# A decoder layer on one core: scores and values of two head pairs side by side in TensorE's program, PSUM banks by product

**Profile.** How to read it: one execution, slowest core, us unless ns; L and a number is a source line. 1 busy time by engine, 2 the same in 40 slices (tenths; PEclk the granted TensorE clock), 3 DMA queues, 4 the chain that set the end, 5 groups by cost and what they waited for, 6 DMA issues and landing times.

```text
span 380.6 us, 9125 instructions
## 1 busy us (share of the span) xinstructions
PE 370.4 (97%) x3034; PEld 288.4 (76%) x3034; DVE 318.7 (84%) x769; ACT 258.2 (68%) x808; POOL 175.9 (46%) x202
## 2 busy tenths in 40 slices
PE   7999999999999999999999999999999999999976
PEld 7777877888778877788877878787778877777423
DVE  4998889879898889878988889878887978866894
ACT  4976667766777577766677667756876667825663
POOL 2666445555464546545555445634555544511000
PEclk9999999999999999999999999999999999999998
DMA  7500000001000100001000100010000000000003
GB/s 245 157 16 2 2 0 2 3 1 43 2 3 0 43 0 0 0 0 41 0 0 0 41 0 0 0 28 13 0 0 0 28 2 3 0 2 0 2 0 110
DMA packets 7190, 7.50 MB, mean 20 GB/s; under 512 B 1280, under 2 KB 5120, under 8 KB 7168
## 3 DMA queue, kind: packets, MB, share of 16 engines
q1 hardware_dynamic: 6736, 6.69, 5.4%
q10 hardware_dynamic: 432, 0.52, 0.4%
HBM read 6.16 MB, written 1.05 MB: 19 GB/s over the span
## 4 chain that ended last, share of the span: by engine, by line
PE 81%; DVE 9%; ACT 5%; issue 3%; POOL 1%; POOLq 0%; DVEq 0%; ACTq 0%
PE o_bank L509 15%; PE turned_bank L500 14%; PE score L490 13%; PE acc_bank L516 7%; PE side_bank L459 4%; PE q_bank L459 3%; PE q_bank L461 3%; PE q_bank L460 3%; PE side_bank L460 3%; PE side_bank L461 3%; PE side_bank L570 3%; ACT prob L805 2%; DVE negmax L985 2%; PE score L632 2%; PE side_bank L563 2%
## 5 line engine op out<-in xcount | busy, mean ns | idle before, releaser
L1377 POOL TENSOR_TENSOR prob<-prob,rinv 128x512 f32<-128x512 f32 x128 | 133.0, 1040 | 146.5 <-DVE rinv L989 146.5
L805 ACT ACTIVATE prob<-score,negmax 128x256 f32<-128x256 f32 x248 | 115.1, 474 | 37.1 <-DVE negmax L985 35.4
L992 DVE COPY pT<-turned_bank 128x512 f32<-128x512 f32 x124 | 84.2, 679 | 14.0 <-PE turned_bank L500 12.4
L985 DVE TENSOR_REDUCE negmax<-score 128x2 f32<-128x512 f32 x124 | 84.4, 681 | 2.7 <-PE score L490 0.7
L500 PE MATMUL turned_bank<-ident,prob 128*128 128x128 f32 x496 | 76.8, 277 | 0.3 <-DVE pT L992 0.2
L509 PE MATMUL o_bank<-pT,v_sb 128*64 128x256 f32 x504 | 68.3, 392 | 0.0
L500 PEld LDWEIGHTS turned_bank<-ident,prob 128*128 128x128 f32 x496 | 56.4, 141 | 8.4 <-POOL prob L1377 0.7
L805 ACT ACTIVATION_READ_ACCUMULATOR prob<-score,negmax 128x1 f32 x248 | 50.9, 205 | 0.0
L977 DVE TENSOR_TENSOR q_lo<-q_bank,q_hi 128x512 fp32r<-128x512 f32 x63 | 43.4, 689 | 8.2 <-ACT q_hi L796 6.6
L509 PEld LDWEIGHTS o_bank<-pT,v_sb 128*64 128x64 f32 x504 | 30.5, 136 | 19.7 <-issue 9.2
L490 PE MATMUL score<-q_hi 64*128 64x256 f32 x248 | 41.6, 330 | 0.2
(11 more groups left out here) (252 smaller groups left out, 665.7 us busy)
## 6 DMA issues: line engine op xcount, KB each, us to landing
c_sb<-in_ctx_dram SPq DMA_DIRECT2D x8, 256.0 KB, 2.7
x_sb<-in_x_dram SPq DMA_DIRECT2D x8, 128.0 KB, 2.5
out_dram<-xn_all SPq DMA_DIRECT2D x4, 256.0 KB, 2.2
big<-in_L_attn_wk_dram ACTq DMA_DIRECT2D x2, 256.0 KB, 4.6
big<-in_L_attn_wq_dram SPq DMA_DIRECT2D x2, 256.0 KB, 5.0
big<-in_L_attn_wv_dram SPq DMA_DIRECT2D x2, 256.0 KB, 5.9
wo_sb<-in_L_attn_w_out_dram SPq DMA_DIRECT2D x1, 512.0 KB, 7.1
w_sb<-in_L_ffn_w_dram SPq DMA_DIRECT2D x2, 256.0 KB, 4.4
```

The lines of the kernel that those rows point to most:

```text
L805: last = nc.scalar.activation(prob[:, slot, t, :], banks[r][:, t * S:(t + 1) * S], ACT.Exp, bias=negmax[:, slot, t:t + 1], scale=1.0, accu ...
L985: nc.vector.tensor_reduce(negmax[:, slot], banks[r][:].rearrange("p (t k) -> p t k", k=S), X_AXIS, ALU.max, negate=True).then_inc(max_done, 1)
L992: nc.vector.tensor_copy(pT[:, slot].rearrange("p k q -> p (k q)"), bank[:]).then_inc(pT_done, 1)
L1377: nc.gpsimd.tensor_tensor(prob[:, slot], prob[:, slot], rinv[:, slot].unsqueeze(2).to_broadcast([P, QT, S]), ALU.mult).then_inc(prob_done, 1)
```

**Timings so far.**

- device time, median of 3 runs: 381.77 us (381.09 to 382.79)
- span of the profiled execution: 380.6 us
- PE busy: 370.4 us (97%)
- weight loads (PEld) busy: 288.4 us (76%)
- DVE busy: 318.7 us (84%)
- ACT busy: 258.2 us (68%)
- POOL busy: 175.9 us (46%)
- chain that ended last: PE 81%, DVE 9%, ACT 5%, issue 3%, POOL 1%

**Reference program.**

```python
def attn(x, norm_scale, wq, wk, wv, w_out, b_out):      # H = 16, E = 64
    h = _rmsnorm(x, norm_scale)
    q = jnp.einsum('bsd,dhe->bshe', h, wq)
    k = jnp.einsum('bsd,dhe->bshe', h, wk)
    v = jnp.einsum('bsd,dhe->bshe', h, wv)
    weights = jax.nn.softmax(jnp.einsum('bqhd,bkhd->bhqk', q * E ** -0.5, k), axis=-1)
    new_vals = jnp.einsum('bhqk,bkhd->bqhd', weights, v)
    return jnp.einsum('bqhe,hed->bqd', new_vals, w_out) + b_out

def xattn(k, v, q, Wk, Wv, bv, Wq, bq, Wo, bo):         # one head of 128
    kp, vp, qp = k @ Wk.T, v @ Wv.T + bv, q @ Wq.T + bq
    probs = jax.nn.softmax(jnp.einsum('bqd,bkd->bqk', qp, kp) / sqrt(128), axis=-1)
    return jnp.einsum('bqk,bkd->bqd', probs, vp) @ Wo.T + bo

x = x + attn(_layernorm(x), ...)                        # x: (8, 256, 128)
x = x + xattn(ctx_1024, ctx_1024, _layernorm(x), ...)   # ctx: (8, 512, 128)
x = x + ffn(_layernorm(x), w1, b1, w2, b2)              # F = 512, activations and weights quantised
```

**Change tried.** The step program and its table of places are gone; each engine has its order written out for the first batch, a middle batch and the last. Seven PSUM banks are handed out product by product (`banks[0]` to `banks[6]`), with `acc_bank` apart. In TensorE's order of a middle batch, scores and values stand in these groups: values 7; scores 3, scores 4, values 0, values 1; scores 5; values 2, values 3, scores 6, scores 7; values 4, values 5, scores 0, scores 1 (of the next batch); scores 2, values 6. The products themselves, their sizes and passes are the same. The semaphore of the side tasks is replaced by one for each product.

```diff
--- before.py
+++ after.py
-        score_bank = [bank("score0"), bank("score1")]
-        turned_bank = bank("turned_bank")
-        q_banks = [bank("q_bank0"), bank("q_bank1")]
-        pT_bank = [turned_bank, q_banks[1]]
-        side_bank = bank("side_bank")
-        o_bank = bank("o_bank")
+        banks = [bank(f"bank{k}") for k in range(7)]
         acc_bank = bank("acc_bank")
 
-        fourth_banks = (o_bank, acc_bank)
-        wq_bank = q_banks[0][:].bitcast(F16)
+        score_bank = [banks[0], banks[1]]
+        pT_bank = [banks[2], banks[6]]
+        side_bank = banks[4]
+        o_bank = banks[3]
+        q_bank = banks[5]
+        wq_bank = q_bank[:].bitcast(F16)
         h_banks = [*score_bank, *pT_bank]
-        yT_banks = [q_banks[0], o_bank, *pT_bank]
...
-            def step(kind, b, parity, i, j):
...
+            def mid(b, p, i):
+                pe.wait_ge(pT_done, b * H)
+                values(7, 1 - p, banks[0])
+                pe.wait_ge(prob_done, b * H + 1)
+                turn_probs(0, banks[2])
+                pe.wait_ge(o_done, b * PAIRS - 1)
+                project_out(6)
+                pe.wait_ge(load_c[1 - p], (i + 1) * 16)
+                turn_context(1 - p, banks[3], ct_raw)
+                pe.wait_ge(prob_done, b * H + 2)
+                turn_probs(1, banks[1])
+                pe.wait_ge(o_done, b * PAIRS)
+                project_out(7)
+                pe.wait_ge(pT_done, b * H + 1)
+                project_qk(4, p, banks[2])
+                pe.wait_ge(exp_done, b * H + 5)
+                pe.wait_ge(prob_done, b * H + 3)
+                turn_probs(2, banks[6])
+                pe.wait_ge(pT_done, b * H + 2)
+                project_values(3, p, banks[1])
+                project_values(2, p, banks[0])
+                pe.wait_ge(ct_lo_done, b)
+                pe.wait_ge(prob_done, b * H + 4)
+                turn_probs(3, banks[3])
+                pe.wait_ge(v_done[3], b + 1)
+                scores(3, banks[4], banks[1])
+                pe.wait_ge(pT_done, b * H + 3)
+                scores(4, banks[6], banks[2])
+                pe.wait_ge(v_done[2], b + 1)
+                values(0, p, banks[5])
+                pe.wait_ge(pT_done, b * H + 4)
+                values(1, p, banks[0])
+                pe.wait_ge(xn2_done, b)
+                turn_normed(xn2, banks[3], xt_raw)
+                pe.wait_ge(exp_done, b * H + 7)
+                project_qk(5, p, banks[4])
+                pe.wait_ge(exp_done, b * H + 8)
+                turn_probs(4, banks[1])
+                project_values(1, p, banks[5])
+                pe.wait_ge(xt_lo_done, b)
+                cross_queries(banks[3])
+                pe.wait_ge(o_done, b * PAIRS + 2)
+                project_qk(6, p, banks[0])
+                pe.wait_ge(pT_done, b * H + 5)
+                pe.wait_ge(prob_done, b * H + 6)
+                turn_probs(5, banks[1])
+                pe.wait_ge(q_lo_done, b * PAIRS + 6)
+                pe.wait_ge(v_done[1], b + 1)
+                scores(5, banks[6], banks[5])
+                project_out(0)
+                pe.wait_ge(pT_done, b * H + 6)
+                turn_probs(6, banks[1])
+                cross_scores(0, banks[3])
+                pe.wait_ge(exp_done, b * H + 10)
+                project_qk(7, p, banks[2])
+                pe.wait_ge(pT_done, b * H + 7)
+                pe.wait_ge(prob_done, b * H + 8)
+                turn_probs(7, banks[1])
+                pe.wait_ge(exp_done, b * H + 11)
+                turn_normed(xn1, banks[6], th_raw)
+                pe.wait_ge(prob_done, b * H + 9)
+                pe.wait_ge(q_lo_done, b * PAIRS + 7)
+                turn_probs(8, banks[0])
+                project_out(1)
+                pe.wait_ge(exp_done, b * H + 12)
+                cross_scores(1, banks[5])
+                values(2, p, banks[4])
+                pe.wait_ge(pT_done, b * H + 8)
+                values(3, p, banks[1])
+                pe.wait_ge(x_exp_done[0], b)
+                scores(6, banks[3], banks[6])
+                pe.wait_ge(o_done, b * PAIRS + 4)
+                pe.wait_ge(pT_done, b * H + 9)
+                scores(7, banks[0], banks[1])
+                pe.wait_ge(prob_done, b * H + 10)
+                turn_probs(9, banks[2])
+                pe.wait_ge(x_exp_done[1], b)
+                project_qk(0, 1 - p, banks[5])
+                pe.wait_ge(prob_done, b * H + 11)
+                turn_probs(10, banks[4])
+                pe.wait_ge(exp_done, b * H + 13)
+                turn_cross_probs(0, banks[3])
+                pe.wait_ge(pT_done, b * H + 10)
+                turn_cross_probs(1, banks[2])
+                project_out(2)
+                project_out(3)
+                pe.wait_ge(exp_done, b * H + 14)
+                pe.wait_ge(prob_done, b * H + 12)
+                turn_probs(11, banks[6])
+                pe.wait_ge(pT_done, b * H + 11)
+                project_qk(1, 1 - p, banks[4])
+                values(4, p, banks[5])
+                pe.wait_ge(pT_done, b * H + 12)
+                values(5, p, banks[6])
+                pe.wait_ge(px_lo_done[1], b)
+                scores(0, banks[0], banks[2])
+                pe.wait_ge(o_done, b * PAIRS + 5)
+                pe.wait_ge(q_lo_done, b * PAIRS + 10)
+                scores(1, banks[5], banks[4])
+                pe.wait_ge(prob_done, b * H + 13)
+                pe.wait_ge(px_lo_done[0], b)
+                turn_probs(12, banks[3])
+                pe.wait_ge(o_done, b * PAIRS + 6)
+                project_qk(2, 1 - p, banks[6])
+                pe.wait_ge(c_rows_lo_done, b)
+                pe.wait_ge(exp_done, b * H + 16)
+                weigh_context(banks[1])
+                project_out(4)
+                pe.wait_ge(exp_done, b * H + 18)
+                pe.wait_ge(prob_done, b * H + 14)
+                turn_probs(13, banks[2])
+                project_qk(3, 1 - p, banks[0])
+                pe.wait_ge(prob_done, b * H + 15)
+                pe.wait_ge(q_lo_done, b * PAIRS + 11)
+                turn_probs(14, banks[6])
+                pe.wait_ge(u_done, b)
+                cross_out(banks[1])
+                pe.wait_ge(prob_done, b * H + 16)
+                turn_probs(15, banks[5])
+                pe.wait_ge(pT_done, b * H + 13)
+                project_values(0, 1 - p, banks[3])
+                project_out(5)
+                pe.wait_ge(exp_done, b * H + 20)
+                pe.wait_ge(pT_done, b * H + 15)
+                scores(2, banks[6], banks[4])
+                pe.wait_ge(v_done[0], b + 2)
+                values(6, p, banks[3])
...
+            def mid(b, p, i):
...
+                dve.wait_ge(px_hi_done[1], b)
+                cross_probs_lo(1, banks[2])
+                dve.wait_ge(q_hi_done, b * PAIRS + 10)
+                split_lo(1, banks[4])
+                cross_probs_lo(0, banks[3])
+                maxima(15, banks[1])
+                dve.wait_ge(score_raw, b * H + 18)
+                maxima(0, banks[0])
+                maxima(1, banks[2])
+                dve.wait_ge(score_raw, b * H + 20)
+                maxima(2, banks[5])
+                invert_sums(14)
+                dve.wait_ge(exp_done, b * H + 16)
+                invert_sums(15)
+                dve.wait_ge(exp_done, b * H + 17)
+                invert_sums(0)
+                dve.wait_ge(exp_done, b * H + 18)
+                invert_sums(1)
+                maxima(3, banks[4])
+                dve.wait_ge(q_hi_done, b * PAIRS + 11)
+                split_lo(2, banks[6])
+                keep_turned(12, banks[3])
+                dve.wait_ge(pT_raw, b * H + 14)
+                keep_turned(13, banks[2])
+                dve.wait_ge(pT_raw, b * H + 15)
+                keep_turned(14, banks[6])
+                dve.wait_ge(exp_done, b * H + 19)
+                invert_sums(2)
+                dve.wait_ge(ox_raw, b)
+                cross_residual(b, banks[1])
+                dve.wait_ge(q_hi_done, b * PAIRS + 12)
+                dve.wait_ge(x2_done, b)
+                split_lo(3, banks[0])
+                statistics(2, x2_of(b))
+                dve.wait_ge(ln_stats[2], b)
+                invert_sums(3)
+                moments(2)
+                dve.wait_ge(pT_raw, b * H + 16)
+                keep_turned(15, banks[5])
+                dve.wait_ge(ln_rstd[2], b)
+                normalise(2, batch_tiles(xn3_all, b), x2_of(b), xn3_done)
+                dve.wait_ge(xn3_done, b)
+                row_maxima(b)
...
```

More of the change, by code:

```diff
@@ L91, in decoder_layer @@
     LAST = B - 1
[L94 to L116, removed]
     def wait(eng, sem, value):
@@ L363, in decoder_layer @@
         y_raw = sem("y_raw")
-        ROUNDED_BY_ACT = [(0, FT - 1), (1, FT - 2), (1, FT - 1)]
[L368 to L399, removed]
+        x_rinv_done = sem("x_rinv_done")
@@ new lines, in decoder_layer @@
+        xw_raw = sem("xw_raw")
+        xw_hi_done = sem("xw_hi_done")
```

(106 more changed lines are left out.)

1480 lines of the change are left out of this document (1064 added, 416 removed).

**Effect.** The kernel now needs 1.5% more time.

The kernel after takes 388.06 us (median of 4 runs, 386.15 to 389.03) against 382.28 us for the kernel before in the same measurement: ratio 1.0147, 95% interval 1.0121 to 1.0172. It is 1.5% slower. Three of the four executions had a mean granted clock of 0.990 (387.93 to 389.03 us), the fourth one of 0.999 (386.15 us).

What follows compares the result with a forecast made beforehand. TensorE was taken to bound the loop. Saving 1.1 to 1.6 us a batch, less up to 0.3 and 0.2, nets 0.6 to 1.1; over 7.5 batches about 6.5 us, giving 375.3 us, range 371 to 380.

Steps and rivals of the forecast that it cites:

- What bounds the loop: TensorE, busy for all 45.00 us of the loop stretch; time moves only with a denser stream or new waits.
- The gain from fewer changes of shape: Middle batch: 27 changes of the array's shape become 16, at 0.10 to 0.15 us each, saving 1.1 to 1.6 us.
- three more places where an fp32r product follows an fp32 one: In TensorE's order of a batch, a cost of up to 0.3 us set against the saving.
- The new waits: TensorE waiting for VectorE, through score bursts and its queue at the batch's end; 0.2 us a batch.
- VectorE's queue at the end of a batch: Maxima, low parts, copies, cross residual and statistics stand ahead of the copy values 7 need, with hardly any slack.
- The strongest counter-case: VectorE gets its bursts too late, TensorE waits over 1.5 us in each batch; about 385 us; slower had chance 0.09.
- bursts of scores: Four scores reach VectorE in one burst, with VectorE already busy 87% of the loop stretch.
- one and a half batches' worth of the gain: Share outside the six loop batches of the net 0.6 to 1.1 us a batch, counted over 7.5 batches.
- the tail: The part after the last batch, said to keep its work.

Runs made afterwards that it cites:

- the attempt in the old kernel: Kernel before, with the three side tasks that part values from scores moved behind the scores of their steps; 393.63 us, ratio 1.0324.

**Why the prediction was wrong.**

**The main cause.** Changing every engine's order put wide GpSimd operations beside VectorE's normalisations. In the old kernel a normalising instruction on 128x128 took at most 0.35 us, and none of the 48 ran beside a wide GpSimd operation, since GpSimd stood idle behind the factor it had just made; in the new one GpSimd goes straight on, and 26 of the 48 take 0.65 to 1.11 us. VectorE, which in the new order has its maxima and copies right behind them, then delivers late, and TensorE waits: 6.3 + 1.7 + 1.4 us in six loop batches, so 1.6 us a batch, 1.0 to 1.2 us of it at each turn of a batch. With GpSimd made to wait for the three normalisations of a loop batch, and nothing else changed, the kernel took 373.34 us instead of 388.06: ratio to the old kernel 0.980 (0.974 to 0.986) instead of 1.015. A loop batch fell from 41.8 to 39.7 us. The opposite test holds as well: a GpSimd operation put beside the normalisations of the old kernel, whose VectorE order was left alone, lengthened them (0.91 for 0.60 us a pair) and VectorE's busy time by 4.3 us.

The Trainium skill's page "SBUF — State Buffer", section "Who interferes with whom", has a rule that fits this: VectorE and GpSimd share one pair of SBUF ports, a `tensor_scalar` in a 2-port mode takes that pair, and whichever of the two comes second is blocked until the other's instruction has ended. The trace agrees: the instruction that started at 109.86 us beside a GpSimd operation of 1.04 us that started at the same time took 1.11 us. That the stretched instruction ran in such a mode is not shown by a run here.

**What bounds the loop.** The prediction said that TensorE does, and that only a denser stream or new waits could move the time. That was right, and both happened: TensorE's busy time fell by 9.8 us and its idle time rose by 15.5 us, which makes the 5.7 us between the two spans.

**The gain from fewer changes of shape** was put at 1.1 to 1.6 us a batch, for 11 changes fewer of 0.10 to 0.15 us each. The direction was right and the size too small. With the waits out of the way a loop batch took 39.7 us against 41.8, so 2.0 us less. Both factors of the term were small. In the traces a loop batch has 27 changes before and 14 after, 13 fewer: the prediction counted the values of pair 6 and those of pair 7 as two groups, and they stand next to each other across the turn of the batch. And a stretch of like products costs at both of its ends, in the distance of its first product to the next and in that of its last one to what follows. One pair of values takes 1.02 us by itself and two together 1.88, so the two ends cost 0.16 us; for scores, 0.89 and 1.63 us, it is 0.15 us; a stretch of turned tiles loses 0.09 us ahead of values and 0.06 us behind scores, 0.15 us again. Since there are as many stretches as changes, 13 times 0.15 to 0.16 us makes 2.0 us, which is an estimate, and what was measured. Of one batch, start to start, the values fell from 8.11 to 7.51 us, the turned probabilities from 7.36 to 6.69 and the scores from 7.26 to 6.68. No run isolated the changes of shape from the rest of the new order, since the attempt in the old kernel made a wait of its own. The prediction also took off up to 0.3 us for three more places where an fp32r product follows an fp32 one. No run shows such a cost: from the last turned tile to the projection behind it there are 0.03 us and to the projection's second product another 0.20, together as much as the 0.11 and 0.12 us inside each kind. The Trainium skill's page "TensorEngine Tiling (Array Packing)", section "Key Properties", says that a change of the tiling mode drains the engine; the longer distances at the borders agree with it.

**The new waits** were put at 0.2 us a batch. This is the step that failed. Holding GpSimd back gave 2.1 us a batch, and that much had eaten the whole gain: six loop batches took 250.53 us before the change, 250.60 us after it and 238.26 us with GpSimd held back. Of the 2.1 us, 1.6 are the three waits above; the rest shows in longer distances between TensorE's products, as 3.44 instead of 3.05 us a batch for the projections of values. The prediction looked near the right place but not at it: it named VectorE's queue at the end of a batch, up to the copy that values 7 need, and TensorE does not wait for that copy. It waits for the next one, of the new batch's first head, and ahead of that one stands the normalisation of the cross attention's result, which the prediction's list left out. And it took VectorE's instructions at the durations of the old trace, which hold only beside the old GpSimd order. The strongest counter-case it named, TensorE waiting for VectorE for over 1.5 us in each batch and a time of about 385 us, comes close in its numbers (1.6 us and 388 us); slower had a chance of 0.09. Its reason was another, bursts of scores at a VectorE with little slack. The bursts are still there in the kernel with GpSimd held back, and that one has no wait worth naming in the loop, with VectorE busy for 39.77 of 45 us. So it was not the bursts by themselves, and not VectorE's load.

How much was the order of VectorE's queue and how much the stretching? Both are needed for the wait at the turn: with VectorE's first maxima and copies of the next batch moved ahead of the normalisation the kernel took 384.47 us, 3.6 us less than the new one, and the last five loop batches 41.36 us each instead of 41.99; a part of the wait came back, for another stretched normalisation. With GpSimd held back and VectorE's order left as it was, TensorE has no repeated wait in the loop, so without the stretching the new queue order costs next to nothing.

**The first batch and the tail.** The prediction gave the parts outside the loop one and a half batches' worth of the gain and took the tail as unchanged in cost. Instead about 2 us were lost ahead of the loop and 2.9 us behind it. Behind it, ScalarE scales the second weight only when the last but one values are out; VectorE waits 1.48 us for it, TensorE then 1.66 us for VectorE, and in the profiled execution the granted clock was 0.51, the level of 1.2 GHz, for 3.5 us from about 1 us behind that wait, which cost another 1.3 us. With the scaling made earlier that part of the trace took 42.58 us instead of 45.31, though the whole time, 386.49 us, is not clearly apart from 388.06: the granted clock fell in that execution too, ahead of the loop, where nothing had been changed. With the earlier scaling, GpSimd held back and two orders of the first batch mended, the kernel took 369.86 us, ratio to the old one 0.972 (0.966 to 0.977). The gain of the first batch's two new orders was not measured by itself in time. In the traces the part ahead of the loop took 54.81 us with them and 56.23, 56.52 and 56.77 us in the three kernels without them whose clock had not fallen there, so 1.4 to 2.0 us less.

**What to carry to other kernels.**

When an order is written anew, look at what runs at the same time on GpSimd and VectorE, not only at each queue by itself: a duration of VectorE taken from the old trace is good only beside the old neighbours. In a new trace, compare mean durations and the busy time of each engine at equal instruction counts; a busy time that rises without new work points to contention, and the waits that it makes are booked elsewhere. Holding back an engine with slack until the tight one has passed can be worth more than the reordering that exposed it: here it was worth 14.7 us.

**What the runs showed of the hardware.**

A VectorE `TENSOR_SCALAR` on 128x128 fp32 from SBUF to SBUF took 0.33 to 0.35 us alone and 0.65 to 1.11 us when it started behind a GpSimd `TENSOR_TENSOR` operation of 0.72 to 1.06 us that was still running, and it ended about 0.1 us after that operation did. One that had started 0.16 us ahead of such an operation kept its 0.33 us. The extra time is booked as VectorE's busy time and not as a wait. Maxima and copies out of PSUM on 128x512 (0.68 us) showed no such stretching beside the same operations. A change of the array's shape between stretches of full-array, values and scores products cost 0.15 to 0.16 us at the granted clock of 1.00, by the single and double stretches above. Behind a wait of TensorE of 1.66 to 1.67 us its granted clock fell to the level of 1.2 GHz in two executions and stayed at 1.00 in a third; the fall cost 1.2 to 1.3 us of time.
